# A GRU recommender: x turned by DMA and in 32x32 blocks instead of on TensorE, gates kept in PSUM, two products on GpSimd

## The chip, the cores and the metric

One NeuronCore of one Trainium2 chip runs the whole program. Its engines are TensorE (PE), VectorE (DVE), ScalarE (ACT), GpSimd (POOL) and SyncE (SP). The metric is device microseconds (us) of one execution, lower is better.

## What is computed

512 users (B), 50 time steps (T), width 128. The reference, cut down:

```python
r_e = gather(recent_emb, recent_features)      # [50, 512, 128], one table of 2500 rows a step
def gru_step(h, x):                            # hs = all h of the scan
    r = sigmoid(i_r + h_r); z = sigmoid(i_z + h_z); n = tanh(i_n + r * h_n)
    return (1 - z) * n + z * h
unit = concat([hs, c, hs - c, hs * c])         # c = candidate's row
att = sigmoid(prelu(prelu(unit @ W1 + b1) @ W2 + b2) @ W3 + b3)
def aug_step(h, x, s):                         # second scan, over (hs, att)
    r = sigmoid(cat(x, h) @ Wr); u = s * sigmoid(cat(x, h) @ Wu)
    return (1 - u) * h + u * tanh(cat(r * h, x) @ Wh)
out = dnn(concat([user_row, c, h_final]))      # two batch norms, three layers
```

## The kernel before

Everything is held turned: 128 features on the partitions, the 512 users in the free dimension, so each state is one 128x512 fp32 tile and each PSUM tile one bank. Step k computes GRU step k and, LAG = 5 steps behind, step k - 5 of the second scan. `run` emits six steps, then a hardware loop of 8 steps, then the rest; the names `opening` (steps 0 to 4), steady (5 to 49) and closing (50 to 54) say which form a step takes. All queues are written out by hand, one program for each engine, with semaphores between them; nothing is scheduled by a planner.

A product of fp32 precision is three fp32r matmuls (`exact`): each operand is split into `_hi` (ACT copies it to fp32r) and `_lo` (DVE subtracts). x, h and ah (the state of the second scan) are split so.

Input x: POOL issues four indirect DMAs a step (`gather`, L307), four steps ahead, into `rows[128 users, 4, 128]`. A one-column product `pace` (L339) waits for h of the step before and so holds the gathers to one step's pace. PE turns the four 128x128 blocks (`turn_x`, L641) into the bank `ps_x`, ACT copies `x_hi` (L353), DVE makes `x_lo` (L482).

A steady step on PE: `ps_r` (L735 to L738), `ps_nh`, `ps_z`, `ps_nx`, then for the second scan `ps_a` and `ps_au`, then the input part of `ps_r` for step k + 1, `ps_a` again (its candidate, last matmul L766), the input part of `ps_z`, and the turn of x of step k + 2. Every fourth step (k = 0 mod 4) PE also runs the attention layers of the last four states (L686 to L697). ACT writes the scores (L367), SP stores them to DRAM and reads them back spread over all partitions (`score_all`, L274 and L278); the first of the four is needed in the next step.

A steady step on DVE has 14 operations of 128x512: `x_lo`, `rhn`, `ah_lo`, `n_pre`, `zh`, `zn`, `rh`, `h`, `hc` = h * candidate (L500), `h_lo`, `su` = u * score, `keep`, `take`, `ah`. ACT's sigmoids write r, z, ar and au into SBUF.

Of the kernel before, what the change touches and what calls it, by code (L numbers as in the profile page):

```python
# [35 lines left out]
WHOLE = T - LAG  # L36
HALVES = (slice(0, B // 2), slice(B // 2, B))
# [12 lines left out]
def recommender(nc, recent_idx, user_idx, cand_idx, user_emb, cand_emb, recent_emb,  # L50
# [7 lines left out]
    with ExitStack() as ctx:  # L58
# [36 lines left out]
        fix_rows = sb("fix_rows", [P, 2, NC, P])  # L95
        x_hi = sb("x_hi", [P, 2, B], fp32r)
# [45 lines left out]
        pace = sb("pace", [P, 1])  # L142
# [26 lines left out]
        paced = sem("paced")  # L169
# [54 lines left out]

        def pieces(gru):
# [25 lines left out]
        def _(sp):  # L251
# [18 lines left out]
            for g in range(-(-T // G)):  # L270
# [14 lines left out]
        def _(pool):  # L285
# [43 lines left out]

            def step(i, k):  # L330
                t = RING * i + k
                if (k + 1) % AHEAD == 0 and exists(i, k + 1 + AHEAD):
                    place_indices(i, k + 1 + AHEAD)
                    pool.wait_ge(idx_copied, (RING // AHEAD) * i + (k + 1) // AHEAD + 2)
                if exists(i, k + AHEAD):
                    if not opening(i, k):
                        pool.wait_ge(h_ready, t)
                        count(pool, paced, t - LAG)
                        nc.gpsimd.tensor_tensor(pace[:], identity[:, 0:1], identity[:, 0:1], ALU.mult).then_inc(paced, 1)  # L339
                    elif k == AHEAD:  # L340
                        pool.wait_ge(h_ready, 1)
                    gather(i, k + AHEAD)
# [6 lines left out]
        def _(act):  # L349
            def split_x(i, k):  # L350

                act.wait_ge(x_turned, RING * i + k + 1)
                nc.scalar.activation(x_hi[:, k % 2, :], ps_x[:], ACT.Copy).then_inc(x_hi_ready, 1)  # L353
# [16 lines left out]
            def step(i, k):  # L370
# [6 lines left out]
                if not opening(i, k) and exists(i, k + 1):  # L377
                    split_x(i, k + 1)
                if gru:
                    act.wait_ge(r_done, t + 1)  # L380
                    nc.scalar.activation(r[:], ps_r[:], ACT.Sigmoid, bias=bias_r[:]).then_inc(r_ready, 1)  # L381
                    if exists(i, k - 1 - LAG):

                        act.wait_ge(ah_ready, s)
                        nc.scalar.activation(ah_hi[:], ah[:, (k - 1 - LAG) % 2, :], ACT.Copy).then_inc(ah_hi_ready, 1)  # L385
                if opening(i, k) and k == G - 1:
# [44 lines left out]
        def _(dve):  # L431
# [69 lines left out]

            def step(i, k):
# [4 lines left out]
                if not opening(i, k) and exists(i, k + 1):  # L507
# [35 lines left out]
                if gru:  # L543
                    dve.wait_ge(n_ready, t + 1)
                    nc.vector.scalar_tensor_tensor(out=zn[:], in0=z[:], scalar=1.0, in1=n[:],  # L545
                                                   op0=ALU.subtract, op1=ALU.mult).then_inc(zn_ready, 1)
                if aug:
                    old = ah[:, (k - LAG - 1) % 2, :]
                    for p, (cols, _, _) in enumerate(pieces(gru)):
                        dve.wait_ge(ar_ready, aug_count(s, p))  # L550
                        count(dve, ah_ready, aug_count(s - 1))
                        nc.vector.tensor_tensor(rh[:, cols], ar[:, cols], old[:, cols], ALU.mult).then_inc(rh_ready, 1)  # L552
                if gru:
                    dve.wait_ge(zh_ready, t + 1)
                    dve.wait_ge(zn_ready, t + 1)
                    nc.vector.tensor_tensor(h[:, slot, :], zh[:], zn[:], ALU.subtract).then_inc(h_ready, 1)  # L556
                if gru and not opening(i, k):
                    if k % G == 0:
                        dve.wait_ge(att1_done, group(i, k))
                    product(i, k)  # L560
# [19 lines left out]
                if aug:  # L580

                    new = ah[:, (k - LAG) % 2, :]
                    dve.wait_ge(spread[(k - LAG) % G], 16 * group(i, k - LAG) + 16)
                    dve.wait_ge(au_ready, s + 1)
                    nc.vector.tensor_tensor(su[:], au[:], score_all[:, ((k - LAG) // G) % 2, (k - LAG) % G, :],
                                            ALU.mult).then_inc(su_ready, 1)
                    for p, (cols, _, _) in enumerate(pieces(gru)):
                        dve.wait_ge(su_ready, s + 1)
                        nc.vector.scalar_tensor_tensor(out=keep[:, cols], in0=su[:, cols], scalar=1.0, in1=old[:, cols],
                                                       op0=ALU.subtract, op1=ALU.mult).then_inc(keep_ready, 1)  # L590
                    for p, (cols, _, _) in enumerate(pieces(gru)):
                        dve.wait_ge(hhat_ready, aug_count(s, p))
                        nc.vector.tensor_tensor(take[:, cols], su[:, cols], hhat[:, cols], ALU.mult).then_inc(take_ready, 1)
                    for p, (cols, _, _) in enumerate(pieces(gru)):
                        dve.wait_ge(keep_ready, aug_count(s, p))
                        dve.wait_ge(take_ready, aug_count(s, p))
                        nc.vector.tensor_tensor(new[:, cols], take[:, cols], keep[:, cols], ALU.subtract).then_inc(ah_ready, 1)  # L597
# [37 lines left out]
        def _(pe):  # L635
# [91 lines left out]
            def steady_step(i, k):  # L727
# [20 lines left out]
                count(pe, hhat_ready, s)  # L748
# [6 lines left out]
                count(pe, au_ready, s)  # L755
# [148 lines left out]
```

## Time and profile before

| | us |
|---|---|
| runs, median of 3 (lowest, highest) | 556.95 (556.53, 557.21) |
| profiled execution, own time | 557.25 |
| its span, first to last instruction | 555.4 |
| busy: PE / DVE / ACT / POOL | 526.4 / 496.1 / 315.6 / 252.2 |
| mean granted TensorE clock | 0.986 of full |

The busy numbers count an operation from start to end; neighbours overlap by some tens of ns on DVE and more on PE, so the distance from one start to the next says more about what an engine can do. POOL's rows are rough.

### The profile page before, as it was taken

The numbers are of one execution on the slowest core, as the hardware profiler recorded it, in microseconds if no ns is written. First come the engines' busy times: TensorE is split into PE (matmuls) and PEld (weight loads), VectorE is DVE, ScalarE is ACT, GpSimd is POOL, SyncE is SP. The second block draws the span as 40 slices with busy tenths as digits, with TensorE's granted clock in tenths as the row PEclk, the third lists the DMA queues.
The fourth block names the chain that finished last, engine by engine and source line by source line (L and its number), as shares of the span: only waits on it lengthen the run. The fifth ranks groups of instructions, "written<-read, shape, count | busy, mean of one in ns | idle before, by whom it ended". The sixth has DMA issues, their size and how long they took to land.

```text
span 555.4 us, 7333 instructions
## 1 busy us (share of the span) xinstructions
PE 526.4 (95%) x2275; PEld 365.9 (66%) x2275; DVE 496.1 (89%) x826; ACT 315.6 (57%) x500; POOL 252.2 (45%) x269
## 2 busy tenths in 40 slices
PE   3787999999999999999999999999999999999983
PEld 1543676776776776767766767767767767756660
DVE  6568899999999999999999999999999999998666
ACT  1343665665666665666656656656656656654450
POOL 6777745555365463553643645644555453000000
PEclk9899999999999999999999999999999999999995
DMA  5323510422512412322224234223104216002100
GB/s 116 51 49 50 119 29 25 106 23 31 103 24 30 98 30 51 71 34 79 44 33 94 29 28 96 33 24 100 33 19 104 28 25 107 1 1 77 39 1 0
DMA packets 15739, 28.26 MB, mean 51 GB/s; under 512 B 5302, under 2 KB 5687, under 8 KB 15724
## 3 DMA queue, kind: packets, MB, share of 16 engines
q0 software_dynamic: 6656, 13.64, 18.3%
q1 hardware_dynamic: 9068, 14.44, 8.2%
q8 instruction: 7, 0.11, 0.1%
q14 instruction: 8, 0.07, 0.0%
HBM read 27.96 MB, written 0.11 MB: 51 GB/s over the span
## 4 chain that ended last, share of the span: by engine, by line
PE 81%; DVE 8%; POOL 4%; issue 3%; ACT 2%; DMA 1%; DVEq 0%
PE ps_a L766 6%; PE ps_a L650 4%; PE ps_au L651 4%; PE ps_au L650 4%; PE ps_au L652 4%; PE ps_z L650 4%; PE ps_a L652 4%; PE ps_a L651 4%; PE ps_z L652 4%; PE ps_z L651 4%; PE ps_x L641 4%; POOL rows L307 3%; PE ps_att L697 2%; PE ps_r L735 2%; PE ps_a L754 2%
## 5 line engine op out<-in xcount | busy, mean ns | idle before, releaser
L307 POOL DMA_INDIRECT rows<-recent_emb,idx_now x200 | 216.0, 1080 | 54.4 <-issue 47.7
L339 POOL TENSOR_TENSOR pace<-identity 128x1 f32<-128x1 f32 x41 | 23.9, 582 | 153.5 <-DVE h L556 153.5
L398 ACT ACTIVATE n<-n_pre,sm 128x512 f32<-128x512 f32 x50 | 36.2, 725 | 54.9 <-DVE n_pre L521 54.7
L353 ACT ACTIVATE x_hi<-ps_x 128x512 fp32r<-128x512 f32 x50 | 29.6, 592 | 39.1 <-PE ps_x L641 39.1
L766 PE MATMUL ps_a<-rh,w 128*128 128x512 f32 x90 | 45.9, 591 | 0.0
L407 ACT ACTIVATE au<-ps_au,sm 128x512 f32<-128x512 f32 x50 | 34.4, 689 | 18.2 <-PE ps_au L652 17.6
L411 ACT ACTIVATE h_hi<-h 128x512 fp32r<-128x512 f32 x50 | 31.6, 631 | 22.3 <-DVE h L556 21.1
L404 ACT ACTIVATE ar<-ps_a,sm 128x512 f32<-128x512 f32 (+1 forms) x50 | 32.8, 655 | 20.1 <-PE ps_a L754 10.2
L482 DVE TENSOR_TENSOR x_lo<-ps_x,x_hi 128x512 fp32r<-128x512 f32 x50 | 34.3, 685 | 9.7 <-ACT x_hi L353 9.7
L420 ACT ACTIVATE hhat<-ps_a,sm 128x512 f32<-128x512 f32 x45 | 31.0, 688 | 19.1 <-PE ps_a L766 17.9
L545 DVE SCALAR_TENSOR_TENSOR zn<-z,n 128x512 f32<-128x512 f32 x50 | 34.5, 690 | 6.9 <-ACT n L398 6.8
L552 DVE TENSOR_TENSOR rh<-ar,ah 128x512 f32<-128x512 f32 (+1 forms) x55 | 35.0, 638 | 6.2 <-ACT ar L404 6.2
L597 DVE TENSOR_TENSOR ah<-take,keep 128x512 f32<-128x512 f32 (+1 forms) x55 | 35.0, 643 | 4.7
L513 DVE SCALAR_TENSOR_TENSOR rhn<-ps_nh,sm,r 128x512 f32<-128x512 f32 x50 | 37.2, 744 | 2.1 <-ACT r L381 2.0
L650 PE MATMUL ps_a<-h_hi,w_hi 128*128 128x512 f32 (+1 forms) x95 | 38.2, 402 | 0.0
L650 PE MATMUL ps_z<-x_hi,w_hi 128*128 128x512 f32 x50 | 37.6, 751 | 0.0
L381 ACT ACTIVATE r<-ps_r,bias_r 128x512 f32<-128x512 f32 x50 | 34.2, 685 | 5.6 <-PE ps_r L652 1.9
L385 ACT ACTIVATE ah_hi<-ah 128x512 fp32r<-128x512 f32 x44 | 27.6, 628 | 16.8 <-DVE ah L597 16.6
L652 PE MATMUL ps_a<-h_lo,w_hi 128*128 128x512 f32 (+1 forms) x95 | 37.0, 389 | 0.0
L651 PE MATMUL ps_a<-h_hi,w_lo 128*128 128x512 f32 (+1 forms) x95 | 36.9, 389 | 0.0
L566 DVE TENSOR_TENSOR h_lo<-h,h_hi 128x512 fp32r<-128x512 f32 x50 | 34.6, 692 | 2.5 <-ACT h_hi L411 0.8
L500 DVE TENSOR_TENSOR hc<-h,cand_t 128x512 f32<-128x512 f32 x50 | 34.6, 694 | 2.3
(185 smaller groups left out, 1394.5 us busy)
## 6 DMA issues: line engine op xcount, KB each, us to landing
score_all<-score_dram SPq DMA_DIRECT2D x50, 256.0 KB, 3.8
rows<-recent_emb,idx_now POOLq DMA_INDIRECT x200, 3.7
w<-weights SPq DMA_DIRECT2D x1, 512.0 KB, 3.7
w<-weights SPq DMA_DIRECT2D x1, 256.0 KB, 3.5
score_dram<-score SPq DMA_DIRECT2D x13, 8.0 KB
w<-weights SPq DMA_DIRECT2D x1, 192.0 KB, 2.5
idx_raw<-recent_idx SPq DMA_DIRECT2D x1, 100.0 KB, 2.1
w<-att_w SPq DMA_DIRECT2D x1, 64.0 KB, 3.2
```

Source lines behind the costliest of these rows:

```text
L307: nc.gpsimd.indirect_dma_start(rows[:, k % RING, c, :], None, recent_emb, bass.IndirectOffsetOnAxis(ap=idx_now[:, (k // AHEAD) % 2, k % AH ...
L398: nc.scalar.activation(n[:], n_pre[:], ACT.Tanh, bias=col(IH_N)).then_inc(n_ready, 1)
L500: nc.vector.tensor_tensor(hc[:, k % G, :], h[:, k % RING, :], cand_t[:], ALU.mult).then_inc(hc_ready, 1)
L513: nc.vector.scalar_tensor_tensor(out=rhn[:], in0=ps_nh[:], scalar=col(HH_N), in1=r[:], op0=ALU.add, op1=ALU.mult).then_inc(rhn_ready, 1)
L545: nc.vector.scalar_tensor_tensor(out=zn[:], in0=z[:], scalar=1.0, in1=n[:], op0=ALU.subtract, op1=ALU.mult).then_inc(zn_ready, 1)
L552: nc.vector.tensor_tensor(rh[:, cols], ar[:, cols], old[:, cols], ALU.mult).then_inc(rh_ready, 1)
L566: nc.vector.tensor_tensor(h_lo[:, slot, :], h[:, slot, :], h_hi[:, slot, :].bitcast(fp32), ALU.subtract).then_inc(h_lo_ready, 1)
L597: nc.vector.tensor_tensor(new[:, cols], take[:, cols], keep[:, cols], ALU.subtract).then_inc(ah_ready, 1)
L650: mm(ps[:, cols], w_hi[:, block_, :], hi[:, cols], start=start, stop=False)
L651: mm(ps[:, cols], w_lo[:, block_, :], hi[:, cols], start=False, stop=False)
L652: return mm(ps[:, cols], w_hi[:, block_, :], lo[:, cols], start=False, stop=stop)
L766: mm(ps_a[:], w[:, W_AHH, :], rh[:], start=False, stop=True).then_inc(ah_done, 1)
```

## The change

- From step 7 on (`by_pe` false) PE does not turn x. SP waits for the gathers, stores `rows` to `x_dram` (256 KB), waits for that, and reads it back with four DMAs (`square_x`) in runs of 32 floats, so that each 32x32 block sits on its final place untransposed. DVE turns the blocks with one transpose (`turn_x`) into `x_t` in SBUF, between `keep` and `take`, two steps ahead. SP's one queue now holds these and the scores' DMAs, in the order of the steps.
- ACT makes `x_hi` from `x_t`, after `ah_hi` instead of ahead of `r`.
- POOL makes `x_lo` (`split_x`) between the second and third gather of a step, and `hc` of the step before (`product`) ahead of the gathers. `pace` is gone; `product` waits for h in its place.
- In steady steps the sigmoids of z, ar and au write back into their PSUM banks, and `zn`, `su`, `take` are written into `ps_z` and `ps_au`. The candidate of the second scan goes into `ps_x`, which the turns left free, so `ps_a` can keep ar.
- DVE's `su` (`scale`) moves from behind `h_lo` to ahead of it.
- PE: `ps_nx` is closed ahead of `ps_z`; the input part of `ps_z` waits for h; `ps_au` waits for ah.

SP (`spread_scores` is the body of its loop before):

SP (`spread_scores` is the body of its loop before):

SP (`spread_scores` is the body of its loop before):

```diff
+            def square_x(t):
+
+                slot = t % SLOTS
+                sp.wait_ge(gathered[t % RING], 16 * NC * (t // RING + 1))
+                if t >= TURNED + SLOTS:
+                    sp.wait_ge(x_turned, t - SLOTS + 1)
+                sp.dma_start(x_dram[slot].rearrange("(c p) d -> p c d", p=P), rows[:, t % RING]).then_inc(x_stored, 16)
+                sp.wait_ge(x_stored, 16 * (t - TURNED + 1))
+                source = x_dram[slot].rearrange("(c b) (i d) -> i b c d", b=SQUARE, d=SQUARE)
+                for j in range(P // SQUARE):
+                    sp.dma_start(x_square[SQUARE * j:SQUARE * (j + 1), slot, :].rearrange("b (c d) -> b c d", d=SQUARE),
+                                 source[j]).then_inc(x_squared[slot], 16)
+
+            for t in range(TURNED - AHEAD, T + LAG):
+                if TURNED <= t + AHEAD < T:
+                    square_x(t + AHEAD)
+                if t % G == 0:
+                    spread_scores(t // G - 1)
```

POOL, in `step`:

```diff
+                if exists(i, k - 1) and not opening(i, k - 1):
+                    product(i, k - 1)
                 if exists(i, k + AHEAD):
-                    if not opening(i, k):
-                        pool.wait_ge(h_ready, t)
...
+                    gather(i, k + AHEAD, range(0, NC // 2))
+                if exists(i, k + 1) and not by_pe(i, k + 1):
+                    split_x(i, k + 1)
+                if exists(i, k + AHEAD):
+                    gather(i, k + AHEAD, range(NC // 2, NC))
```

DVE:

```diff
+            def turn_x(i, k):
+
...
+                nc.vector.transpose(x_t[:, k % 2, :], x_square[:, k % SLOTS, :]).then_inc(x_turned, 1)
+
+            def scale(i, k):
+
+                gate, scaled = (ps_au, ps_au) if homed(i, k) else (au, su)
+                dve.wait_ge(spread[(k - LAG) % G], 16 * group(i, k - LAG) + 16)
...
-                    nc.vector.scalar_tensor_tensor(out=zn[:], in0=z[:], scalar=1.0, in1=n[:],
+                    gate, share = (z, zn) if opening(i, k) else (ps_z, ps_z)
...
+                if gru and aug:
+                    scale(i, k)
```

PE, in `steady_step`:

```diff
+                input_gate(i, k, ps_nx, W_IN, n_pre_ready, True).then_inc(nx_done, 1)
                 exact(ps_z, W_HZ, hi, lo, False, True).then_inc(z_done, 1)
-                input_gate(i, k, ps_nx, W_IN, n_pre_ready, True).then_inc(nx_done, 1)
...
-                pe.wait_ge(ar_ready, s + 1)
-                exact(ps_a, W_AHX, state_hi, state_lo, True, False)
+                count(pe, hhat_ready, s)
+                exact(ps_x, W_AHX, state_hi, state_lo, True, False)
...
-                if exists(i, k + 2):
-                    pe.wait_ge(x_lo_ready, t + 2)
-                    turn_x(i, k + 2)
```

How the queues move, at three places. DVE in a steady step, from `h` to `rhn` of the next step, before (L500 is the product with the candidate, L482 the low part of x):

```order
L556 TENSOR_TENSOR h<-zh,zn 128x512
L500 TENSOR_TENSOR hc<-h,cand_t 128x512
L566 TENSOR_TENSOR h_lo<-h,h_hi 128x512
L585 TENSOR_TENSOR su<-au,score_all 128x512
L589 SCALAR_TENSOR_TENSOR keep<-su,ah 128x512
L593 TENSOR_TENSOR take<-su,hhat 128x512
L597 TENSOR_TENSOR ah<-take,keep 128x512
L482 TENSOR_TENSOR x_lo<-ps_x,x_hi 128x512
L513 SCALAR_TENSOR_TENSOR rhn<-ps_nh,sm,r 128x512
```

and after (L567 is `scale`):

```order
L629 TENSOR_TENSOR h<-zh,ps_z 128x512
L567 TENSOR_TENSOR ps_au<-ps_au,score_all 128x512
L637 TENSOR_TENSOR h_lo<-h,h_hi 128x512
L659 SCALAR_TENSOR_TENSOR keep<-ps_au,ah 128x512
L560 STREAM_TRANSPOSE x_t<-x_square 128x512
L666 TENSOR_TENSOR ps_au<-ps_au,hhat 128x512
L670 TENSOR_TENSOR ah<-ps_au,keep 128x512
L581 SCALAR_TENSOR_TENSOR rhn<-ps_nh,sm,r 128x512
```

Two operations are gone, the transpose has come in, and the one that carries the score stands ahead of `h_lo`.

POOL in the hardware loop, one step, before:

```order
L204 REGISTER_ALU [waits h_ready]
L339 TENSOR_TENSOR pace<-identity 128x1 [waits paced]
L307 DMA rows<-recent_emb,idx_now 128x128 x4
```

and after (`hc` is of the step before, `x_lo` of the next one):

```order
L374 TENSOR_TENSOR hc<-h,cand_t 128x512 [waits h_ready]
L340 DMA rows<-recent_emb,idx_now 128x128 x2
L366 TENSOR_TENSOR x_lo<-x_t,x_hi 128x512 [waits x_hi_ready]
L340 DMA rows<-recent_emb,idx_now 128x128 x2
```

The four gathers are cut in two pairs, with a product of 128x512 ahead of each pair.

SP after, from the store of one step's x on, at a step that is a multiple of 4 (`x_square` is the destination in SBUF):

```order
L301 DMA x_dram<-rows 128x4x128 [waits x_turned,gathered0]
L305 DMA x_square<-x_dram 32x16x32 [waits x_stored]
L305 DMA x_square<-x_dram 32x16x32 x3
L288 DMA score_dram<-score 4x512 [waits spread2,spread1,spread3,spread0,score_ready]
L292 DMA score_all<-score_dram 128x512 [waits su_ready,score_stored]
L292 DMA score_all<-score_dram 128x512 x3
L301 DMA x_dram<-rows 128x4x128 [waits x_turned,gathered1]
L305 DMA x_square<-x_dram 32x16x32 [waits x_stored]
L305 DMA x_square<-x_dram 32x16x32 x3
```

Before, this queue held the score rows alone; now a score waits for the store and the four reads that stand ahead of it.

## Rows read from the trace of the kernel before

**Rows 1.** The page: busy us of each engine; the chain that ended last, by engine.

```profile
PE 526.4 (95%) x2275; PEld 365.9 (66%) x2275; DVE 496.1 (89%) x826; ACT 315.6 (57%) x500; POOL 252.2 (45%) x269
...
PE 81%; DVE 8%; POOL 4%; issue 3%; ACT 2%; DMA 1%; DVEq 0%
```

**Rows 2.** Timeline of PE, first matmul of a step: start us, us, engine, line.

```profile
284.65 0.48 PE L735 MATMUL ps_r<-h_hi,w_hi 128*128 128x512 f32 x1
...
306.66 0.48 PE L735 MATMUL ps_r<-h_hi,w_hi 128*128 128x512 f32 x1
...
324.81 0.48 PE L735 MATMUL ps_r<-h_hi,w_hi 128*128 128x512 f32 x1
```

**Rows 3.** Timeline of DVE, the starts of h.

```profile
293.07 0.69 DVE L556 TENSOR_TENSOR h<-zh,zn 128x512 f32<-128x512 f32 x1
...
303.64 0.69 DVE L556 TENSOR_TENSOR h<-zh,zn 128x512 f32<-128x512 f32 x1
...
312.98 0.68 DVE L556 TENSOR_TENSOR h<-zh,zn 128x512 f32<-128x512 f32 x1
...
333.22 0.69 DVE L556 TENSOR_TENSOR h<-zh,zn 128x512 f32<-128x512 f32 x1
```

**Rows 4.** Chain of waits: the turn of x on PE.

```profile
306.47 0.44 PE ps_x L641 x4
```

**Rows 5.** Timeline of DVE, between two of the h above.

```profile
304.37 0.69 DVE L500 TENSOR_TENSOR hc<-h,cand_t 128x512 f32<-128x512 f32 x1
305.10 0.69 DVE L566 TENSOR_TENSOR h_lo<-h,h_hi 128x512 fp32r<-128x512 f32 x1
...
307.04 0.69 DVE L593 TENSOR_TENSOR take<-su,hhat 128x512 f32<-128x512 f32 x1
307.83 0.69 DVE L597 TENSOR_TENSOR ah<-take,keep 128x512 f32<-128x512 f32 x1
...
309.04 0.74 DVE L513 SCALAR_TENSOR_TENSOR rhn<-ps_nh,sm,r 128x512 f32<-128x512 f32 x1
309.69 0.68 DVE L517 TENSOR_TENSOR ah_lo<-ah,ah_hi 128x512 fp32r<-128x512 f32 x1
310.29 0.68 DVE L521 TENSOR_TENSOR n_pre<-ps_nx,rhn 128x512 f32<-128x512 f32 x1
...
311.77 0.69 DVE L545 SCALAR_TENSOR_TENSOR zn<-z,n 128x512 f32<-128x512 f32 x1 [0.19 <-ACT n L398]
```

**Rows 6.** Timeline of POOL: one step, and a pace of the step before.

```profile
293.84 0.19 POOL L339 TENSOR_TENSOR pace<-identity 128x1 f32<-128x1 f32 x1 [4.73 <-DVE h L556]
...
304.49 0.62 POOL L339 TENSOR_TENSOR pace<-identity 128x1 f32<-128x1 f32 x1 [5.30 <-DVE h L556]
305.26 1.39 POOL L307 DMA_INDIRECT rows<-recent_emb,idx_now  x1
...
308.24 1.10 POOL L307 DMA_INDIRECT rows<-recent_emb,idx_now  x1 [0.30 <-issue]
309.64 0.94 POOL L307 DMA_INDIRECT rows<-recent_emb,idx_now  x1 [0.31 <-issue]
```

**Rows 7.** Timeline of DVE: the hc beside the first pace of rows 6.

```profile
293.86 0.71 DVE L500 TENSOR_TENSOR hc<-h,cand_t 128x512 f32<-128x512 f32 x1
```

**Rows 8.** Groups of instructions by line on POOL: the iota.

```profile
L286 POOL IOTA idx_off<- 128x208 int32 x1 | 0.5, 455 | 0.4 <-POOLq L897 0.4
```

**Rows 9.** Timeline of ACT and SP: high part of ah; store and spread of a score.

```profile
308.55 0.63 ACT L385 ACTIVATE ah_hi<-ah 128x512 fp32r<-128x512 f32 x1 [0.23 <-DVE ah L597]
...
298.55 0.26 SPq L274 DMA_DIRECT2D score_dram<-score  x1
300.68 1.75 SPq L278 DMA_DIRECT2D score_all<-score_dram  x4
```

**Rows 10.** DMA issues: xcount, KB each, median us to landing.

```profile
score_all<-score_dram SPq DMA_DIRECT2D x50, 256.0 KB, 3.8
rows<-recent_emb,idx_now POOLq DMA_INDIRECT x200, 3.7
```

More of the change, by code:

```diff
@@ L36 @@
 WHOLE = T - LAG
+TURNED = LAG + 2
+SLOTS = 4
+SQUARE = 32
 HALVES = (slice(0, B // 2), slice(B // 2, B))
@@ L267, in _, with spread_scores @@
                 sp.dma_start(w3_diag[block_j, j:j + 1], att_w3).then_inc(att_loaded, 16)
-            for g in range(-(-T // G)):
+            def spread_scores(g):
                 sp.wait_ge(score_ready, g + 1)
@@ L328, in _, with split_x, product @@
             gather_fixed(1, cand_emb)
+            def split_x(i, k):
+                pool.wait_ge(x_hi_ready, RING * i + k + 1)
+                nc.gpsimd.tensor_tensor(x_lo[:, k % 2, :], x_t[:, k % 2, :], x_hi[:, k % 2, :].bitcast(fp32),
+                                        ALU.subtract).then_inc(x_lo_ready, 1)
+            def product(i, k):
+                if k % G == 0:
+                    pool.wait_ge(att1_done, group(i, k))
+                pool.wait_ge(h_ready, RING * i + k + 1)
+                nc.gpsimd.tensor_tensor(hc[:, k % G, :], h[:, k % RING, :], cand_t[:], ALU.mult).then_inc(hc_ready, 1)
             def step(i, k):
@@ L555, in step @@
                     dve.wait_ge(zn_ready, t + 1)
[L556 to L560, printed above, removed]
+                    nc.vector.tensor_tensor(h[:, slot, :], zh[:], share[:], ALU.subtract).then_inc(h_ready, 1)
+                if gru and aug:
+                    scale(i, k)
                 if opening(i, k) and k < LAG - 1:
@@ L582, in step @@
                     new = ah[:, (k - LAG) % 2, :]
[L583 to L586, printed above, removed]
+                    if not gru:
+                        scale(i, k)
+                    scaled, taken = (ps_au, ps_au) if homed(i, k) else (su, take)
                     for p, (cols, _, _) in enumerate(pieces(gru)):
                         dve.wait_ge(su_ready, s + 1)
[L589 removed]
+                        nc.vector.scalar_tensor_tensor(out=keep[:, cols], in0=scaled[:, cols], scalar=1.0, in1=old[:, cols],
                                                        op0=ALU.subtract, op1=ALU.mult).then_inc(keep_ready, 1)
+                    if exists(i, k + 2) and not by_pe(i, k + 2):
+                        turn_x(i, k + 2)
                     for p, (cols, _, _) in enumerate(pieces(gru)):
                         dve.wait_ge(hhat_ready, aug_count(s, p))
[L593 removed]
+                        dve.wait_ge(keep_ready, aug_count(s, p))
+                        nc.vector.tensor_tensor(taken[:, cols], scaled[:, cols], hhat[:, cols], ALU.mult).then_inc(take_ready, 1)
                     for p, (cols, _, _) in enumerate(pieces(gru)):
@@ L596, in step @@
                         dve.wait_ge(take_ready, aug_count(s, p))
-                        nc.vector.tensor_tensor(new[:, cols], take[:, cols], keep[:, cols], ALU.subtract).then_inc(ah_ready, 1)
+                        nc.vector.tensor_tensor(new[:, cols], taken[:, cols], keep[:, cols], ALU.subtract).then_inc(ah_ready, 1)
                 if opening(i, k) and k >= G - 1:
```

67 lines of the change are left out of this document (45 added, 22 removed).

## The prediction

> **What bounds the kernel now.** I read the page first: PE is busy 95% of the span and DVE 89%, and the chain that ended last lies on PE for 81% [rows 1]. That chain alone would say: take work off PE, get all of it back. So I read the timelines of both engines over one group of four steps (the pattern repeats every four steps, because the attention layers run once in four). On PE the first matmuls of five successive steps run from 284.65 to 324.81: 40.16 us a group, and no idle time is printed ahead of them, as the rows of the other engines have it [rows 2]. On DVE h starts at 293.07, 303.64, 312.98 and, two steps on, 333.22: 40.15 us a group, in steps of 10.57, 9.34, 9.34 and 10.90 [rows 3]. Two of PE's steps without attention take 18.15 together, 9.08 each (324.81 - 306.66), DVE's 9.34. So two bounds lie close together. DVE's starts are 0.60 us apart where nothing is waited for (an operation of 0.69 overlaps its neighbour) and 0.73 where one needs the result just ahead of it [rows 5]; the only idle time within a plain step is 0.2 for `n` from ACT. DVE is as good as full, though the page shows 89%.
>
> **The change, part by part.** The sum is made per group; from step 7 to 49 there are 43 changed steps, 10.75 groups. The profiled execution took 557.25 us, 0.30 above the median of the runs.
>
> *PE, turns removed.* One turn of x holds PE for 0.44 us [rows 4]: 4 x 0.44 = 1.76 a group. PE could run a group in 40.16 - 1.76 = 38.40. `ps_nx` ahead of `ps_z` moves no work. The new waits of PE (h ahead of the input part of `ps_z`, ah ahead of `ps_au`) ask for results that were there before: h ended at 304.33 and PE began the next step only at 306.66 [rows 2, 3]. Cost zero while PE runs behind DVE there; without that cover each costs what h is late.
>
> *DVE, from h to `rhn`.* Before it is 309.04 - 303.64 = 5.40 us: h, `hc`, `h_lo`, `su`, `keep`, `take`, `ah`, `x_lo`, `rhn` [rows 3, 5]. After: `scale` fills the time in which ACT makes `h_hi`. ACT can start at h + 0.73 and takes 0.63 for such a copy [rows 9], so `h_lo` may start at h + 1.42. Then `keep`, the transpose, `take` 0.60 apart, `ah` 0.79 behind `take` (307.83 - 307.04; it needs the result), `rhn` 0.60 behind `ah`: 1.42 + 3 x 0.60 + 0.79 + 0.60 = 4.61. Saved 0.79. From `rhn` to the next h before: 9.34 - 5.40 = 3.94. It stays (`ah_lo` 0.65, `n_pre` 0.60, then 1.48 to `zn` through ACT, then 1.21), but `ah` now ends only 0.1 ahead of `rhn`, and `ah_lo` needs ACT's copy of it, 0.63 [rows 9]: some 0.15 of new wait. The plain step is 4.61 + 3.94 + 0.15 = 8.70.
> The transpose has no row. I take 0.60, the pitch of the nearest operations of its size [rows 5]. It reads one tile where they read two, so the lower end is half, 0.30; it moves data across partitions, which none of them does, so the upper end is twice, 1.20. Reading and writing PSUM in place of SBUF: `n_pre`, which reads PSUM, takes 0.68 like the others, `rhn` 0.74 [rows 5]; no row shows DVE writing PSUM; I take zero and keep 0.06 on each of five operations a step, either way, as bounds.
> The attention steps add what they add now: 10.90 - 9.34 = 1.56 and 10.57 - 9.34 = 1.23. Group of DVE without anything new: 4 x 8.70 + 2.79 = 37.59, less than PE's 38.40.
>
> *POOL, two products a step, and what they do to DVE.* This decides. In [rows 6] `pace`, one column, takes 0.62 us when it starts after `hc` of DVE, and 0.19 when it starts 0.02 ahead of it. It ends at 305.11, `hc` at 304.37 + 0.69 = 305.06: POOL stood until DVE's operation on two SBUF tiles was through. Where `pace` came first, `hc` took 0.71 in place of 0.69 [rows 6, 7]. The two engines exclude each other there. The Trainium skill (SBUF — State Buffer, Who interferes with whom) states that a VectorE instruction with two SBUF inputs and a GpSimd instruction that reads SBUF block each other for the whole instruction, whoever starts second; by that rule, the trace agrees.
> After the change the DVE operations with two SBUF inputs in a plain step are `h_lo` and `ah_lo`; the gates in PSUM take the others out. `product` waits for the same h as `pace` did and starts at h + 0.85 (304.49 - 303.64) [rows 3, 6]. Its length has no row: the iota writes 208 columns in 455 ns [rows 8], 2.19 ns a column, so 512 columns give 1.12; lower end 0.62 (`pace`), upper end 1.41 (a gather, 1.39) [rows 6]. I take 1.12, since the iota is the nearest row that works through columns. Then `h_lo`, due at h + 1.42, starts at h + 2.0: 0.55 late, in each step in which POOL is free at h. `x_lo` waits for `x_hi`, behind `ah_hi` on ACT, and so starts as `ah_lo` ends: no loss.
> The Trainium skill (GPSIMD Engine Reference, Performance versus the Vector engine) gives 4497 ns for such a product of 2048 elements; a quarter is an estimate of 1.12, the same sum.
> Is POOL free at h? Its step: 1.12, two gathers of 1.39 and about 1, then `x_lo` at about h + 6.1, 1.12, two gathers of 1.10 and 0.94 with 0.30 between [rows 6]: it ends at h + 9.8, while the next h starts at h + 8.7. So POOL is ready 1.1 to 1.2 after h in plain steps, in time to block `h_lo` and for longer (0.8), and, with the copy of indices (0.2, every fourth step), just too late, which costs DVE nothing. I take 0.45 as the mean of the four steps: 1.80. Group of DVE: 37.59 + 1.80 = 39.39. That is above PE's 38.40 and is the bound.
>
> *SP and the scores.* The store of x and its four reads go ahead of a score in SP's queue. A score's store and spread start at 298.55 and 300.68 [rows 9], a spread lands 3.8 later [rows 10]: 304.5 at the median. `scale` wants it at 304.2, behind the h of 303.64 [rows 3]; `su` stood two operations later. The last gather of x is issued some 7 us ahead of the score and lands 3.7 later [rows 10]; store 2.1, four reads at 0.44 each by the spreads: SP is free at about 299, 0.5 late. A wait of 0.5 to 1.5 in one step of four, in the place where `h_lo` would be blocked anyway: I add nothing in the sum and 1.0 at the upper end.
> x itself has time: from its last gather to its transpose there is more than a step, and the way is 3.7 + 2.1 + 1.8 + 3.8 = 11.4.
>
> *ACT* is busy 57%; `x_hi` behind `ah_hi` still ends ahead of the need for z. *Opening and closing* steps keep their work; the user's turn moves behind one wait, under 0.3.
>
> **Sum.** (40.16 - 39.39) x 10.75 = 8.3 us: 557.25 - 8.3 = 549.0, against the median 548.7. Own range of this case: from PE's floor (38.40) to a mean block of 0.62 (40.07), 538 to 556.
>
> **The rivals.**
> - *PE stays the bound.* POOL's product is nearer 0.62, or comes mostly after `h_lo`. For it: the margin, 1.2 against 1.42, is small. Then 40.16 - 38.40 = 1.76 x 10.75 = 18.9, so 538.0.
> - *The block eats more than was saved: slower.* DVE stops gaining when the mean block passes (40.16 - 37.59) / 4 = 0.64 a step. With POOL 1.1 late in each plain step, or a product of 1.41, `h_lo` waits 0.8 to 1.1: at 1.0 the group is 41.6, 1.43 x 10.75 = 15 us more, 572; at 0.8, 564. The rule of the SBUF page named above would do just this. A transpose of 1.20 alone adds 0.6 x 4 = 2.4 a group and ends at 39.39 + 2.4 = 41.8, 575.
> - *Scores late.* If the reads of x hold the score's store by 2 us more, `scale` and `h_lo` stand 1 us longer each group: 40.4, 2.6 us slower, 559.5; with half of that no change.
> - *SP becomes the bound.* If a DMA of many short runs takes four times the issue time (1.75 each), SP needs 5 x 1.75 + 2.1 and a quarter of the scores' 3.9, 11.8 a step against 10.04: 75 us slower, 630. Against it: only that 0.44 (1.75 for four) [rows 9] is the issue of 128 rows, and no row shows shorter runs costing more.
>
> **How the numbers follow.** Forecast 0.48, PE the bound 0.17, block or transpose larger 0.22, scores late 0.09, SP 0.04. About 0.2%, 1.1 us, is what a measurement of this kernel can tell from no change. Faster: 0.17 + 0.47 of the forecast + 0.01 = 0.65; within 0.2%: 0.07; slower: 0.28. Predicted is the likeliest case, 548.7. The range leaves out the ends: 537 to 565.
>
> **What would show it.** Steps of DVE of 8.7 to 9.4 without attention; a PE with idle gaps, waiting for `h_lo`; `h_lo` starting 1.9 to 2.2 after h in most steps, at the end of POOL's `hc`, and 1.4 in the rest; the transpose at 0.6 to 0.7; no wait for spread scores over 1.5. I am wrong in the mechanism if PE has no idle time (the floor), if DVE waits longest for DMA (scores or x), or if `h_lo` never meets POOL's product.

## The result and the profile after

The change makes the kernel slower. Its four runs have a median of 569.96 us (569.22 to 572.36), against 557.08 (556.53 to 558.20) in the four of the kernel before: a ratio of 1.0224, with a 95% interval of 1.0196 to 1.0252. The forecast was 548.7, with a range of 537 to 565. The profiled execution is the longest of the four, 572.36 with a span of 570.5; that is 15.1 above the profiled execution of before, and the accounts below are made against it. TensorE's granted clock is no part of it: in every window of 40 us from 80 to 480 it is 1.00 of full, before and after. Only the 20 us from 60 to 80 show 0.83 after, where PE stood waiting in the long score wait described below.

The page after, busy time and chain; it answers to [rows 1].

```profile
PE 524.3 (92%) x2103; PEld 346.3 (61%) x2103; DVE 493.9 (87%) x781; ACT 311.5 (55%) x500; POOL 331.6 (58%) x316
...
DVE 22%; PE 18%; DMA 17%; issue 17%; POOL 14%; ACT 9%; SPq 2%; DVEq 0%; POOLq 0%; ACTq 0%
```

No engine bounds alone now: the chain that was on PE for 81% is spread over five, with DMA for 17% where it had 1%. Two things made it so.

**GpSimd's product blocks `h_lo`, and for longer than taken.** The timeline of DVE after, where [rows 3, 5] stood before: three of the starts of h, the scaling by the score, and the four `h_lo` of one group.

```profile
305.58 0.67 DVE L629 TENSOR_TENSOR h<-zh,ps_z 128x512 f32<-128x512 f32 x1
306.17 0.69 DVE L567 TENSOR_TENSOR ps_au<-ps_au,score_all 128x512 f32<-128x512 f32 x1
307.02 1.21 DVE L637 TENSOR_TENSOR h_lo<-h,h_hi 128x512 fp32r<-128x512 f32 x1 [0.16 <-ACT h_hi L465]
...
315.75 0.68 DVE L629 TENSOR_TENSOR h<-zh,ps_z 128x512 f32<-128x512 f32 x1
...
317.22 1.25 DVE L637 TENSOR_TENSOR h_lo<-h,h_hi 128x512 fp32r<-128x512 f32 x1
...
325.06 0.68 DVE L629 TENSOR_TENSOR h<-zh,ps_z 128x512 f32<-128x512 f32 x1
...
326.50 1.69 DVE L637 TENSOR_TENSOR h_lo<-h,h_hi 128x512 fp32r<-128x512 f32 x1 [0.16 <-ACT h_hi L465]
...
336.23 1.36 DVE L637 TENSOR_TENSOR h_lo<-h,h_hi 128x512 fp32r<-128x512 f32 x1 [0.15 <-ACT h_hi L465]
```

The timeline of POOL in the same stretch, where [rows 6] had `pace`: the four `hc`, and one `x_lo`. The third `hc` stands behind the copy of indices, which comes once in a group.

```profile
306.39 1.28 POOL L374 TENSOR_TENSOR hc<-h,cand_t 128x512 f32<-128x512 f32 x1 [1.72 <-DVE h L629]
...
312.80 1.44 POOL L366 TENSOR_TENSOR x_lo<-x_t,x_hi 128x512 fp32r<-128x512 f32 x1 [2.47 <-ACT x_hi L404]
...
316.61 1.30 POOL L374 TENSOR_TENSOR hc<-h,cand_t 128x512 f32<-128x512 f32 x1
...
326.36 1.29 POOL L374 TENSOR_TENSOR hc<-h,cand_t 128x512 f32<-128x512 f32 x1 [0.16 <-POOL idx_now L333]
...
335.74 1.29 POOL L374 TENSOR_TENSOR hc<-h,cand_t 128x512 f32<-128x512 f32 x1
```

Add start and length. The `hc` end at 307.67, 317.91, 327.65 and 337.03, the `h_lo` at 308.23, 318.47, 328.19 and 337.59: each `h_lo` ends 0.54 to 0.56 after its `hc`, wherever it began. A blocked operation does not show as idle time; it shows as its own length, 1.21 to 1.69 in place of 0.69. The blocks (what each takes over 0.69) are 0.52, 0.56, 1.00 and 0.67, 2.75 a group.

The groups by line, after (count, then busy time and mean ns of one): `h_lo` took 692 ns on average before.

```profile
L637 DVE TENSOR_TENSOR h_lo<-h,h_hi 128x512 fp32r<-128x512 f32 x50 | 59.0, 1179 | 6.1 <-ACT h_hi L465 5.8 <-issue 0.3
L567 DVE TENSOR_TENSOR ps_au<-ps_au,score_all 128x512 f32<-128x512 f32 x44 | 30.5, 693 | 17.6 <-DMA score_all<-score_dram 17.3 <-ACT ps_au L461 0.4
L585 DVE TENSOR_TENSOR ah_lo<-ah,ah_hi 128x512 fp32r<-128x512 f32 x44 | 30.4, 690 | 1.3
L560 DVE STREAM_TRANSPOSE x_t<-x_square 128x512 f32<-128x512 f32 x43 | 30.0, 698 | 0.0
...
L374 POOL TENSOR_TENSOR hc<-h,cand_t 128x512 f32<-128x512 f32 x45 | 57.9, 1286 | 35.9 <-DVE h L629 34.5 <-POOL idx_now L333 0.6
L366 POOL TENSOR_TENSOR x_lo<-x_t,x_hi 128x512 fp32r<-128x512 f32 x43 | 57.1, 1327 | 100.1 <-ACT x_hi L404 100.1
```

Only `h_lo` is stretched. The operations with an operand in PSUM, `ah_lo` and the transpose keep the length of any 128x512 operation.

**Scores come late.** Second row above: the scaling by the score waited for DMA for 17.3 us. The timeline of SP at the first score (which ACT began to write at 59.15, for 0.68):

```profile
55.72 0.40 SPq L301 DMA_DIRECT2D x_dram<-rows  x1
...
59.94 1.55 SPq L305 DMA_DIRECT2D x_square<-x_dram  x3
61.54 0.49 SPq L301 DMA_DIRECT2D x_dram<-rows  x1
64.46 2.16 SPq L305 DMA_DIRECT2D x_square<-x_dram  x4
66.66 0.40 SPq L288 DMA_DIRECT2D score_dram<-score  x1
68.63 1.77 SPq L292 DMA_DIRECT2D score_all<-score_dram  x4
```

and on DVE the first operation that needs it:

```profile
63.45 0.68 DVE L629 TENSOR_TENSOR h<-zh,ps_z 128x512 f32<-128x512 f32 x1
71.76 0.70 DVE L567 TENSOR_TENSOR ps_au<-ps_au,score_all 128x512 f32<-128x512 f32 x1 [7.63 <-DMA score_all<-score_dram]
```

The score was there at 59.83, and its store was issued at 66.66, 6.8 later, behind the last reads of one x and then the store, its landing and the four reads of the next. SP's list of waits (us in total, times, longest) shows what the stores of x stand for:

```profile
SPq L301 <- DMA rows<-recent_emb,idx_now: 223.1, 41, 46.0
```

41 of the 43 stores waited for a gather, the first of them for 46.0, until 55.72. The second, at 61.54, stands right behind the reads that ended at 59.94 + 1.55 = 61.49. Two later waits are of 3.0 each. The chain of waits shows the first of these two, start and length of each piece:

```profile
139.83 4.04 DMA rows<-recent_emb,idx_now
143.89 2.31 DMA x_dram<-rows
148.29 4.04 DMA score_dram<-score
152.35 3.12 DMA score_all<-score_dram
```

The last gather of x, x's store, four read issues (143.89 + 2.31 to 148.29), then only the score: the score's way has become x's way plus its own. A queue that runs in order makes one item's inputs the other's. The order is not all of this wait, though. The score was ready at 146.90, so SP held it for 1.4; its store then needed 4.1 until the spread could be issued, where the others need 1.4 to 3.1.

**The account.** Over the 41 steps from the sixth h (63.45) to the h at 489.21 the kernel after takes 425.8, before 411.0: 14.8 of the 15.1. The step with the 7.6 wait takes 17.41 for 9.34: 8.1. The two with 3.0 take 11.54 and 11.58 for 9.33: 4.5. The rest, ten groups of 40.40 (10.17 + 9.32 + 9.69 + 11.22) against 40.15 [rows 3], is 2.5. That makes 15.0 for 14.8; in the two steps with a wait of 3.0 `h_lo` came too late to meet `hc` and took 0.68.

### The profile page after: what moved, and what is told of

Its sections match the earlier page's. It is cut to its first block, busy times and chain, and to the rows that moved or that the text cites. A ratio compares the mean times of both kernels' runs of the same rounds, so it can differ in the third digit from the quotient of the medians.

```text
span 570.5 us, 7298 instructions
## 1 busy us (share of the span) xinstructions
PE 524.3 (92%) x2103; PEld 346.3 (61%) x2103; DVE 493.9 (87%) x781; ACT 311.5 (55%) x500; POOL 331.6 (58%) x316
## 2 busy tenths in 40 slices
DMA packets 129261, 50.84 MB, mean 89 GB/s; under 512 B 96806, under 2 KB 119207, under 8 KB 129244
## 3 DMA queue, kind: packets, MB, share of 16 engines
HBM read 39.23 MB, written 11.38 MB: 89 GB/s over the span
## 4 chain that ended last, share of the span: by engine, by line
DVE 22%; PE 18%; DMA 17%; issue 17%; POOL 14%; ACT 9%; SPq 2%; DVEq 0%; POOLq 0%; ACTq 0%
POOL rows L340 10%; DMA score_all<-score_dram 5%; DVE h_lo L637 4%; DMA rows<-recent_emb,idx_now 4%; DMA score_dram<-score 4%; DMA x_dram<-rows 3%; DVE ah L670 3%; DVE keep L659 3%; DVE h L629 3%; DVE ps_au L666 2%; ACT h_hi L465 2%; POOL x_lo L366 2%; SPq L305 2%; DVE n_pre L589 2%; ACT n L450 2%
## 5 line engine op out<-in xcount | busy, mean ns | idle before, releaser
L366 POOL TENSOR_TENSOR x_lo<-x_t,x_hi 128x512 fp32r<-128x512 f32 x43 | 57.1, 1327 | 100.1 <-ACT x_hi L404 100.1
L374 POOL TENSOR_TENSOR hc<-h,cand_t 128x512 f32<-128x512 f32 x45 | 57.9, 1286 | 35.9 <-DVE h L629 34.5
L637 DVE TENSOR_TENSOR h_lo<-h,h_hi 128x512 fp32r<-128x512 f32 x50 | 59.0, 1179 | 6.1 <-ACT h_hi L465 5.8
L839 PE MATMUL ps_x<-rh,w 128*128 128x512 f32 x90 | 45.9, 592 | 0.0
L567 DVE TENSOR_TENSOR ps_au<-ps_au,score_all 128x512 f32<-128x512 f32 x44 | 30.5, 693 | 17.6 <-DMA score_all<-score_dram 17.3
L474 ACT ACTIVATE hhat<-ps_x,sm 128x512 f32<-128x512 f32 x45 | 31.0, 689 | 18.9 <-PE ps_x L839 18.9
L617 DVE SCALAR_TENSOR_TENSOR ps_z<-ps_z,n 128x512 f32<-128x512 f32 x45 | 31.3, 696 | 5.4 <-ACT n L450 4.1
L589 DVE TENSOR_TENSOR n_pre<-ps_nx,rhn 128x512 f32<-128x512 f32 x50 | 34.2, 684 | 0.6
L670 DVE TENSOR_TENSOR ah<-ps_au,keep 128x512 f32<-128x512 f32 x44 | 30.5, 692 | 4.6
L811 PE MATMUL ps_r<-h_lo,w_hi 128*128 128x512 f32 x45 | 20.6, 457 | 13.5 <-DVE h_lo L637 12.6
L596 DVE TENSOR_TENSOR zh<-ps_z,h 128x512 f32<-128x512 f32 x45 | 30.8, 684 | 2.0 <-ACT ps_z L445 1.5
L585 DVE TENSOR_TENSOR ah_lo<-ah,ah_hi 128x512 fp32r<-128x512 f32 x44 | 30.4, 690 | 1.3
```

The costliest lines, as they stand in the source:

```text
L366: nc.gpsimd.tensor_tensor(x_lo[:, k % 2, :], x_t[:, k % 2, :], x_hi[:, k % 2, :].bitcast(fp32), ALU.subtract).then_inc(x_lo_ready, 1)
L374: nc.gpsimd.tensor_tensor(hc[:, k % G, :], h[:, k % RING, :], cand_t[:], ALU.mult).then_inc(hc_ready, 1)
L589: nc.vector.tensor_tensor(n_pre[:], ps_nx[:], rhn[:], ALU.add).then_inc(n_pre_ready, 1)
L637: nc.vector.tensor_tensor(h_lo[:, slot, :], h[:, slot, :], h_hi[:, slot, :].bitcast(fp32), ALU.subtract).then_inc(h_lo_ready, 1)
L670: nc.vector.tensor_tensor(new[:, cols], taken[:, cols], keep[:, cols], ALU.subtract).then_inc(ah_ready, 1)
L839: mm(ps_x[:], w[:, W_AHH, :], rh[:], start=False, stop=True).then_inc(ah_done, 1)
```

## The experiments

**Scores first.** On SP the score's transfers go ahead of x's store in the same step.

```diff
             for t in range(TURNED - AHEAD, T + LAG):
-                if TURNED <= t + AHEAD < T:
-                    square_x(t + AHEAD)
                 if t % G == 0:
                     spread_scores(t // G - 1)
+                if TURNED <= t + AHEAD < T:
+                    square_x(t + AHEAD)
```

> The changed kernel with one edit: in SP's queue the scores go ahead of the store and the reads of x, not behind them. Theory A (late scores cost a part of their own): scale waits 17.3 us in all for spread scores in the changed kernel (7.6 once, 3.0 twice, 0.2 to 1.1 else); these waits go, but the small ones stood in for the block of h_lo, so about 12 us come back: 557 to 560. Theory B (only the block of h_lo by GpSimd's product costs): 568 to 571. Theory C (DMA rings are full, whatever the order): 565 to 571, with scale still waiting over 2 us in some steps.

Measured: 562.14 (561.45 to 564.67), ratio to before 1.0105 (1.0072 to 1.0138); 7.8 less than the changed kernel. The first score's store on SP is now at 60.74, and the only wait for a score left on DVE is

```profile
66.34 0.70 DVE L567 TENSOR_TENSOR ps_au<-ps_au,score_all 128x512 f32<-128x512 f32 x1 [1.46 <-DMA score_all<-score_dram]
```

The groups stay at 40.38 (10.17 + 9.33 + 9.66 + 11.22). So the order cost about 8 at the median, 10.9 between the two profiled executions, nearly all in three steps. That is less than the 12 of the first theory (557 to 560) and rules out the other two. The kernel is still slower than before: there is a second cause.

**Product late.** On POOL the old `pace` comes back ahead of the first pair of gathers, and `hc` goes behind that pair, so that it starts 3.3 to 4.4 us after h.

```diff
-                if exists(i, k - 1) and not opening(i, k - 1):
-                    product(i, k - 1)
                 if exists(i, k + AHEAD):
+                    if not opening(i, k):
+                        pool.wait_ge(h_ready, t)
+                        count(pool, paced, t - LAG)
+                        nc.gpsimd.tensor_tensor(pace[:], identity[:, 0:1], identity[:, 0:1], ALU.mult).then_inc(paced, 1)
...
+                if exists(i, k - 1) and not opening(i, k - 1):
+                    product(i, k - 1)
```

> The changed kernel with one edit: GpSimd makes hc behind the first two gathers, where VectorE has no operation on two SBUF tiles, and a one-column product paces the gathers as in the kernel before. Theory of the block: h_lo goes from 1.18 us back to 0.69, the group of four steps from 40.4 to 38.4 to 39 (TensorE's floor), 549 to 555, with the late scores left in. Rival (the block is hidden under late scores, or the product blocks elsewhere): 565 to 571, and another VectorE operation is as long as h_lo was.

Measured: 554.51 (553.32 to 559.27), ratio 0.9958 (0.9932 to 0.9985), as the theory of the block had it. `h_lo` takes 714 ns, plain steps without a score wait are 8.75 to 8.82, and the first wait for a score has grown from 7.6 to 9.9.

**Both.** The two edits together.

> Both edits: scores first in SP's queue, hc behind the first two gathers. If the two costs are apart and TensorE's floor of 38.4 a group is reached: 536 to 541. If VectorE has its own bound near 39.4: 547 to 550. If the DRAM path for x costs by itself (DMA or SP late): over 555.

Measured: 542.93 (542.75 to 543.24), ratio 0.9746 (0.9725 to 0.9768): it beats the kernel before by 14.7 and the changed one by 27.0, and lies 2 above the range expected for PE's floor. Page, then timeline of POOL, then of PE:

```profile
PE 510.6 (94%) x2103; PEld 349.9 (65%) x2103; DVE 471.8 (87%) x781; ACT 312.1 (58%) x500; POOL 340.5 (63%) x357
...
PE 55%; DVE 13%; POOL 12%; issue 11%; ACT 5%; DMA 3%; SPq 0%; DVEq 0%
```

```profile
306.69 0.19 POOL L387 TENSOR_TENSOR pace<-identity 128x1 f32<-128x1 f32 x1 [0.24 <-POOL idx_now L335]
...
309.61 1.30 POOL L376 TENSOR_TENSOR hc<-h,cand_t 128x512 f32<-128x512 f32 x1
311.30 1.34 POOL L368 TENSOR_TENSOR x_lo<-x_t,x_hi 128x512 fp32r<-128x512 f32 x1 [0.38 <-ACT x_hi L408]
```

```profile
307.87 0.40 PE L812 MATMUL ps_r<-h_hi,w_hi 128*128 128x512 f32 x1
316.42 0.39 PE L812 MATMUL ps_r<-h_hi,w_hi 128*128 128x512 f32 x1
...
319.76 1.07 PE L763 MATMUL ps_att<-h,w_hs 128*32 128x512 f32 x8 [0.38 <-POOL hc L376]
...
329.36 0.50 PE L812 MATMUL ps_r<-h_hi,w_hi 128*128 128x512 f32 x1
338.01 0.40 PE L812 MATMUL ps_r<-h_hi,w_hi 128*128 128x512 f32 x1
```

`hc` is as long as ever (1.30), but beside operations that have no second SBUF operand, or only at the edge of one. PE's groups take 38.69 and 38.24 by turns (12.94 or 12.48, 8.66, 8.55, 8.55), 38.46 in the mean: PE is the bound again, but for the groups of 38.69, in which it waits 0.38 for the late `hc`. Alone the two edits give 7.8 and 15.5; together 27.0, more than the sum. Between the profiled executions it is 29.5 against 10.9 + 17.9 = 28.8, so most of the excess lies within the spread of the runs. That each defect hid a little of the other fits the first score wait, 9.9 in place of 7.6: a DVE that is not blocked comes earlier for its score.

**Narrow product.** `hc` on POOL over one column of 512, at its old place, and the scores still late; the other 511 columns are left out.

```diff
-                nc.gpsimd.tensor_tensor(hc[:, k % G, :], h[:, k % RING, :], cand_t[:], ALU.mult).then_inc(hc_ready, 1)
+                nc.gpsimd.tensor_tensor(hc[:, k % G, 0:1], h[:, k % RING, 0:1], cand_t[:, 0:1], ALU.mult).then_inc(hc_ready, 1)
```

> The changed kernel, but GpSimd's hc product covers one column of 512, so hc and with it the attention's input are left out in the main. It stands at the same place in the queue. Theory of the block: h_lo at 0.7 to 0.75 us, group 38.4 to 39, 549 to 555, the same as with the product moved. If the time of GpSimd itself counted (x_lo late because the queue is full) and not the block, this would be faster than the moved product by more than 3 us.

Measured: 551.96 (551.73 to 552.18), ratio 0.9906 (0.9884 to 0.9927), in the range expected for the block. `h_lo` is 696 ns, plain steps 8.73 to 8.76, score waits 15.6. With the same instructions in the same queues and only the product's columns gone, the block is gone: it comes from the product's running time, and neither from its place in the queues nor from the gathers beside it.

**Half product.** Scores first, and `hc` over columns 0 to 255 (same line, `0:B // 2` for `0:1`); the other half is left out.

> The changed kernel with the scores' store and spread ahead of x's store on SP, and hc on GpSimd over 256 of its 512 columns (the other half of hc is left out). Theory (the wait in h_lo is for the GpSimd product, so it shrinks with the product's length): the product takes about 0.7 us and no longer outlasts h by more than 0.1 to 0.3, a group of four steps takes 38.6 to 39.3, and the time is 545 to 550. Rival (the wait does not depend on the product's length): 562, as with the full product. Second rival (any wait left over costs a whole step's alignment): 551 to 556.

Measured: 545.41 (544.93 to 546.00), ratio 0.9781 (0.975 to 0.9812). Groups by line, of POOL and DVE:

```profile
L374 POOL TENSOR_TENSOR hc<-h,cand_t 128x256 f32<-128x256 f32 x45 | 33.2, 737 | 36.0 <-DVE h L629 34.4 <-POOL idx_now L333 0.8
...
L637 DVE TENSOR_TENSOR h_lo<-h,h_hi 128x512 fp32r<-128x512 f32 x50 | 39.9, 799 | 5.9 <-ACT h_hi L465 4.2 <-issue 0.3
```

In the group at 308 to 339 `h_lo` takes 1.13, 0.80, 0.69 and 0.72: a block of 0.44 in the step with the copy of indices, where POOL is last to be free, and 0.11 or less elsewhere. A group takes 38.7. All three numbers of the theory hold: the block shrinks with the product's length.

**hc on DVE.** Scores first, `pace` back on POOL, `hc` on DVE behind h as before the change; `x_lo` stays on POOL.

```diff
+                if gru and not opening(i, k):
+                    if k % G == 0:
+                        dve.wait_ge(att1_done, group(i, k))
+                    product(i, k)
```

> Scores first, hc on VectorE again behind h (as in the kernel before), GpSimd keeps the one-column pace and x_lo. No block of h_lo; VectorE has 14 operations a step as before. Theory: VectorE is the bound, 38.6 + 4 x 0.3 to 0.6 = 39.8 to 41 a group where half of hc fills the wait for h_hi: 552 to 558. Rival (TensorE is the bound with its 38.6, VectorE had slack): 543 to 546.

Measured: 554.75 (553.68 to 555.11), ratio 0.994 (0.9917 to 0.9963), steps 9.20, 9.20, 11.02 and 10.18, 39.60 a group, and one step of 12.6 with a score wait of 3.0. With the scores first in both, the group is 0.78 shorter than with `hc` on POOL ahead of the gathers (40.38): at that place in POOL's queue handing `hc` over was worse than keeping it. Against the 37.59 of the prediction's sum the operation would cost DVE (39.60 - 37.59) / 4 = 0.50 a step, an estimate, as no run shows DVE's own group below PE's.

**au in SBUF.** ACT and DVE keep au, `su` and `take` in SBUF (`homed` always false); once on the changed kernel, once on the version with both orders mended.

```diff
-            return exists(i, k) and not (isinstance(i, int) and RING * i + k == T - 1)
+            return False
```

> The changed kernel, with u, su and take of the second scan in SBUF again (homed false). scale then reads two SBUF tiles at h + 0.6, GpSimd's hc waits for its end at h + 1.3 and h_lo for hc: a block of 1.2 in place of 0.69 a step. Theory of the block: group 42 to 42.5, 585 to 595. Rival (it is no matter where the gates lie): 568 to 572.

Measured: 581.62 (581.25 to 581.99), ratio 1.0428 (1.0407 to 1.045), groups 41.56 (9.92 + 9.83 + 11.38 + 10.43). That is 11.7 above the changed kernel, less than expected. DVE and POOL by line:

```profile
L567 DVE TENSOR_TENSOR su<-au,score_all 128x512 f32<-128x512 f32 x50 | 44.9, 899 | 15.9 <-DMA score_all<-score_dram 13.2 <-ACT au L461 2.6
...
L374 POOL TENSOR_TENSOR hc<-h,cand_t 128x512 f32<-128x512 f32 x45 | 65.6, 1459 | 34.9 <-DVE h L629 33.5 <-POOL idx_now L333 0.6
```

> Scores first and hc late as in e3_both, with u, su and take in SBUF. hc then meets take (h + 3.2) and ah (h + 4.0), which read two SBUF tiles: hc of 1.3 us is in front of ah. Theory of the block: ah or take 1.3 to 1.9 us long, 0.6 to 1.2 lost a step, 560 to 585. Rival: 543 as in e3_both.

Measured: 582.04 (578.03 to 583.31), ratio 1.0424 (1.0373 to 1.0475), 39 above the same kernel with au in PSUM. DVE by line:

```profile
L670 DVE TENSOR_TENSOR take<-su,hhat 128x512 f32<-128x512 f32 x45 | 50.2, 1115 | 0.8 <-ACT hhat L478 0.5
L589 DVE TENSOR_TENSOR ah_lo<-ah,ah_hi 128x512 fp32r<-128x512 f32 x44 | 47.9, 1090 | 1.6
```

The same multiplication takes 693 ns with `ps_au` and 899 with `au`, and POOL's `hc` beside it 1286 and 1459: with two SBUF operands each engine is stretched in the steps in which it comes second, with one in PSUM neither is. In the second kernel the late `hc` meets `take`, again with two SBUF operands, in some steps (1.55 at 353.06) and `ah_lo` in others (1.19 at 342.68). Keeping au and its two products in PSUM is what lets POOL work beside DVE here: it is worth 39 us with both orders mended, and 11.7 without.

**One block turned.** The kernel before, with PE turning one of x's four blocks from step 7 on.

```diff
-                turn(rows[:, k % RING], ps_x, x_turned)
+                if isinstance(i, int) and RING * i + k < FIRST + 1:
+                    turn(rows[:, k % RING], ps_x, x_turned)
+                else:
+                    nc.tensor.transpose(ps_x[:, 0:P], rows[:, k % RING, 0, :], identity[:]).then_inc(x_turned, 1)
```

> The kernel before, but from step 7 on TensorE turns one 128x128 block of x in place of four; the other three keep old contents, so x is wrong by three quarters. TensorE's group falls by 4 x 0.33 = 1.3 us. Theory of two bounds close together (VectorE's own steps of 9.34, 39.0 of work and 0.7 of waits for n a group): 551 to 555, with h still 9.34 apart in plain steps. Rival (TensorE alone is the bound, as the chain of waits has it at 81%): 542 to 544.

Measured: 557.84 (556.58 to 558.75), ratio 1.0000 (0.9983 to 1.0016): nothing, where 551 to 555 was expected, and 542 to 544 by the rival that goes by the chain. Windows of PE, the turns into `ps_x` alone (stretch, busy time and count), of the kernel before and then of this one, and this one's chain:

```profile
62.00:504.00 442.00, 25.74 (x172) 1.00 0.27 52
```

```profile
62.00:504.00 442.00, 11.65 (x43) 1.00 0.28 52
...
DVE 52%; issue 24%; ACT 9%; PE 9%; POOL 4%; DMA 1%; DVEq 1%
```

14 us of PE's work went and the steps of h are still 10.6, 9.34, 9.34 and 10.9. PE's chain share fell from 81% to 9% without a gain: DVE had been a bound all along, with the same 40.15, and had less slack than was expected.

**No trip.** Both orders mended, x not restacked through DRAM: SP handles only scores, DVE turns `rows` as they lie. The restacking is left out, so x's blocks stand in the wrong order.

```diff
-                nc.vector.transpose(x_t[:, k % 2, :], x_square[:, k % SLOTS, :]).then_inc(x_turned, 1)
+                dve.wait_ge(gathered[k % RING], 16 * NC * (i + k // RING + 1))
+                nc.vector.transpose(x_t[:, k % 2, :], rows[:, k % RING].rearrange("p c d -> p (c d)")).then_inc(x_turned, 1)
```

> The kernel with both orders mended (scores first on SP, hc late on GpSimd) without x's trip through DRAM: SP handles only scores, and DVE turns the gathered rows themselves, so that x's blocks stand in the wrong order (the restacking is left out). Theory (the trip is hidden and loads nothing that matters): 541 to 543, like the kernel with the trip. Rival (the transfers of the trip slow the gathers, the scores' trips or the instructions): under 538.

Measured: 540.05 (539.42 to 542.32), ratio 0.9693 (0.9655 to 0.9731), between the two expectations. The seventh h, on DVE, without and with the trip:

```profile
71.39 0.68 DVE L630 TENSOR_TENSOR h<-zh,ps_z 128x512 f32<-128x512 f32 x1
```

```profile
74.32 0.68 DVE L633 TENSOR_TENSOR h<-zh,ps_z 128x512 f32<-128x512 f32 x1
```

The 2.9 us are all ahead of this h; from there on the steps are alike to 0.1 (8.82, 8.75, 10.5 or 10.73, 10.16 or 10.36). Of the 2.9, 2.1 is there at the sixth h (61.91 and 64.00). The profiled executions of this case have that h anywhere from 61.91 to 64.20, in no order that follows the edits, so whether the trip costs something at the start stays open. The 50.84 - 28.26 = 22.6 MB of transfers that the page no longer counts cost the steady steps nothing.

## Why the prediction was wrong

*Bounds and DVE's plain step without the block: held.* Two bounds at the same 40.15 is what one block turned showed. The plain step of 8.70 was measured at 8.73 to 8.76 in the narrow product; the transpose taken at 0.60 has a pitch of 0.62 (318.99 to 319.61 in the group above); operands in PSUM cost nothing; `x_lo` meets `ah_lo` only at its edge (it took 1.44 in place of 1.29 where it began 0.39 behind it, `ah_lo` kept its 0.69); SP was not the bound. PE's floor of 38.40 was measured at 38.24 where it waited for nothing, in the narrow product and in every second group with both orders mended. DVE's own group of 37.59 lies below that and was never seen by itself.

*The block: the mechanism was right, a term of the sum was mis-sized.* The step was "I take 0.45 as the mean of the four steps: 1.80"; measured 0.69 and 2.75, which puts DVE's group at 37.59 + 2.75 = 40.34, and 40.40 was measured. (The two plain steps fit to 0.06; the two with attention miss by 0.3 in opposite directions, so part of this agreement is luck.) The break-even was 0.64. Two terms went into it. The product was taken at 1.12 from the iota's row, by slope alone; it takes 1.29. The half product gives the form: 737 ns for 256 columns and 1286 for 512 is 2.14 a column, near the iota's 2.19, plus 0.19, and `pace` of one column, where nothing blocks it, takes 0.19 in [rows 6]. The start-up had its row and was left out. It did little harm by itself: `h_lo` ends 0.55 after `hc` and not its full 0.69, and the three steps that were counted came to 0.52 + 0.56 + 0.67 = 1.75, for 1.80 in the sum. The whole excess is the fourth step, the one with the copy of indices, which was called "just too late, which costs DVE nothing". The prediction's own figures, 1.1 to 1.2 plus 0.2 for the copy, put `hc` at h + 1.3 to 1.4 there, ahead of the `h_lo` at h + 1.42. It was measured at h + 1.30 (326.36), 0.14 ahead of `h_lo`, which is the worst moment, and the block was the longest, 1.00. In a scheme where whoever is second waits for the whole operation, being a little later makes the wait longer, up to a point at which it vanishes; a mean over four steps should not have counted on that point. As a sign the prediction names an `h_lo` that starts 1.9 to 2.2 after h; it starts 1.44 after h (307.02 - 305.58) and is long instead. The recorded rival "the block eats more than was saved" named this; at 0.69 its own sum gives (0.69 - 0.64) x 4 x 10.75 = 2.2 us.
The rule that the Trainium skill states (SBUF — State Buffer, Who interferes with whom), blocking for the whole instruction whoever comes second, is borne out at full strength: `h_lo` behind `hc` by up to 1.00, `hc` behind `su` (a mean of 1459 ns), and nothing where DVE's operation has one operand in PSUM. The other estimate from it (GPSIMD Engine Reference, Performance versus the Vector engine), 1.12 as a quarter of what an addition of two tiles of 2048 elements takes, came out 0.17 under the measured 1.29; a start-up of 0.19, which is not divided by four with the columns, explains 0.14 of that.

*The scores: a term put at nothing, and the larger part of the loss against the kernel before.* The step was "I add nothing in the sum and 1.0 at the upper end", and the rival with 0.09 priced it at 2.6. It cost 12.5 of the profiled execution's 15.1, and 7.8 by the medians. The sum treated steady steps, where SP was to be 0.5 late. What it missed is that SP's queue now waits for gathers. At the start these held the first store of x until 55.72, two whole ways of x then ran back to back, and the score stood behind the second. The steady waits were within what was taken (0.2 to 1.1 in seven groups); the outliers, 7.6 and twice 3.0, were not in the range at all. By the prediction's own sign its mechanism is wrong "if DVE waits longest for DMA", and so it does: 17.3 for scores is the longest of DVE's waits.

Together: 7.8 for the order of the scores and 2.5 for the groups stand for 10.3 of the 12.9 between the medians. In the scores-first run 1.5 more lies ahead of the sixth h (64.20, before 62.68), within the scatter of that h named above, and 1.1 in the two steps after it, where a score wait of 1.46 is left. Against the forecast of 548.7 the miss is 21.3: the block's (2.75 - 1.80) x 10.75 = 10.2 is the largest piece, the order of the scores with 7.8 the second. The forecast gain of 8.3 hung on the size of the block, and 0.95 more a group turned it into a small loss.

## What to carry to other kernels

Here work on GpSimd cost VectorE nothing beside operations with an operand in PSUM, and 0.5 to 1.0 us a time beside `h_lo`, which reads two SBUF tiles. Place such work by its place in the queue, price its length as start-up plus slope, and count the step in which it starts just ahead of the VectorE operation as the dearest, not as free. When a periodic transfer joins a queue that carries an urgent one, put the urgent one first, and price the wait at the start of the program apart from the steady steps. A chain that lies on one engine for 81% does not say what the time would be without that engine's work; compare the period of the next engine before expecting a gain.

## What was not expected of the hardware

- A VectorE operation that is blocked by GpSimd is recorded as longer (1.21 to 1.69 us for 0.69) and ended 0.54 to 0.56 after GpSimd's in all four steps of the group, wherever it began. Waits of this kind stand in no list of waits; a mean length (1179 ns for 692) is where they show.
- The transpose of 32x32 blocks of a 128x512 fp32 tile takes 698 ns, like an elementwise operation on one.
- A store of an 8 KB score took 1.31 us to issue and 4.04 to land at 148.29, where twelve of its kind take 0.26 to 0.41. That made the larger part of one of the two waits of 3.0. The other has none of it: its store was issued at 353.18, 1.95 after the score was ready, took 0.41, and the spread landed 4.17 after its issue. Why the transfers were slow is open: no run took them apart, and with the scores first neither delay is seen.
